# Products that nobody reads, issued by TensorE in five waits of a fused attention and feed-forward kernel

## The chip, the cores and the metric

The kernel runs on one core of a Trainium2 chip. The metric is the device time of one execution, in microseconds (us); smaller is better. A core has five engines with instruction queues of their own: TensorE (PE; its weight loads are listed apart as PEld), VectorE (DVE), ScalarE (ACT), GpSimd (POOL) and SyncE (SP), which here only issues DMAs. The engines wait for each other through semaphores. An engine that is drained has finished everything issued before.

## The reference

Eight batches of 256 tokens with 256 channels go through four layers, each added to its input:

```python
x = x + _L0_xattn_ref(_layernorm(x), ctx_768, ...)   # top-k attention over the context, a state-space layer
x = x + _L0_ffn_ref(_layernorm(x), ...)              # routed leaves q, k, v; attention between tokens; leaves f
x = x + _L1_xattn_ref(_layernorm(x), ctx_768, ...)   # 16-head attention over the context
x = x + _L1_ffn_ref(_layernorm(x), ...)              # mixture of 8 experts, 4 chosen, and a shared part
```

The second layer and the third matter here. In the second, each of the functions q, k, v and f sends a token down a binary tree of depth 8 to one of 256 leaves, and the leaf is a small network of 16 hidden units of its own:

```python
for _ in range(DEPTH):
    logit = jnp.einsum('bsd,bsd->bs', x, nw[node]) + nb[node]
    node = 2 * node + 1 + (logit > 0).astype(jnp.int32)
leaf = node - NN
h = act(jnp.einsum('bsd,bsdl->bsl', x, w1[leaf]) + b1[leaf])
return jnp.einsum('bsl,bsld->bsd', h, w2[leaf]) + b2[leaf]
```

q, k and v read the normalised input; an attention between the 256 tokens of a batch follows, y = xn + att v; and f reads y. All arithmetic on the path of the change is fp32.

## The kernel before

`program` runs six phases one after the other: `first_stage`, `group_products` named "gq" for q, k and v (nf = 3), `token_attention`, `group_products` named "gf" for f (nf = 1), `second_attention` and `moe`. `Core.phase` (L185) closes each: a block ends when every engine is drained and has arrived (the block of gq and gf opens in L1704, that of the attention between tokens in L2173), then the phase's semaphores are cleared (L189), and a second barrier of all engines follows (L190). Nothing of the next phase is issued ahead of it. On each engine the instructions run in the order of the code.

**`group_products`** sorts the tokens by groups of 8 leaves, so that 128 tokens at a time meet the 128 hidden units of a group. TensorE counts the tokens of each group (`count`), ranks them (`rank`) and packs the order in which tiles and groups meet into two words (`words_of`); VectorE works out each token's place; GpSimd writes the tokens to their places in DRAM by 16 indirect DMAs (`place`, L1713); SP loads them back in 16 tiles of 128 (`tile`, L1750), six of them ahead. Each engine reads the two words into registers (`read_words`, L1681) and then runs 47 units: TensorE transposes the tiles (`turn`, L2015 and L2017), forms the hidden units (`hidden`, L2029) and the outputs (`output`, L2039); ScalarE copies the transposed tile and the weights and applies the activation, VectorE masks and adds up. For gq the placing is spread over the routing; for gf it stands alone ahead of the first unit. GpSimd scatters the finished tokens back (`give_back`, L1722) and waits until they are stored.

**`token_attention`** loads q, k and v of four batches ahead (L2180), SP then loads the node weights and biases of f's tree (`nw`, `nb`) and the leaf weights of f, while GpSimd gathers the leaves' biases by indirect DMA (L1583). VectorE adds biases to q, k and v (`complete`, L2285); its queue holds, in this order, the first batch's `complete`, a wait for `nw` and `nb`, two negations of `nb` (L2315), the second batch's `complete` and the first batch's `maximum` (L2252). TensorE transposes q and k (`turn`, L2343) and forms the scores (`scores`, L2361).

**`second_attention`** begins on TensorE with the first batch's keys (`key_product(0, 0)`, L2793, 4 calls of 256 columns), which need only the context; then come the transposed tokens (`x_turned(0)`, L2773), which wait for SP's load, GpSimd's addition and VectorE's normalising of the first batch, and the queries (`query_product`, L2793). After that it goes through the batches in an order written out by hand, with parts of two batches interleaved (scores L2827).

**`moe`** forms, in 4 turns of 512 tokens, gate and up products for 12 units (`gate_up`, L3229: for each of the two matrices 2 calls of 512 columns) and the down products.

`core.ctxT` holds the context transposed, 96 partitions by 2 halves by 2048 columns, fp32, and stays in SBUF from the first stage on. The arguments of `pe.matmul` are the output in PSUM, the stationary operand (its columns become the output's partitions) and the moving operand.

Of the kernel before, what the change touches and what calls it, by code (L numbers as in the profile page):

```python
# [15 lines left out]
P = 128  # L16
B = 8
S = 256
# [1545 lines left out]
        last.then_inc(self.G_ps, 1)  # L1564


class LeafBiases:


# [45 lines left out]
def group_products(core, name, first, nf, leaves, weights, places, rows, beside, gelu=False,  # L1615
# [9 lines left out]
    with ExitStack() as own:  # L1625
# [20 lines left out]
        psX, psH = ([core.ps(own, f"{name}_ps{w}{n}", [P, 512]) for n in range(2)] for w in "XH")  # L1646
        psY = [core.ps(own, f"{name}_psY{n}", [P, 512]) for n in range(3)]
        psZ = core.ps(own, f"{name}_psZ", [P, 512])
# [29 lines left out]
        def read_words(eng, f):  # L1678

            eng.wait_ge(words_in, f + 1)  # L1680
            return [eng.value_load(words[0:1, w, f:f + 1], min_val=0, max_val=(1 << WORD) - 1)  # L1681
                    for w in range(WORDS)]
# [3 lines left out]
        def read_later(eng, found, f, u):  # L1686

            if f == 0 and u == LATER:
                for k in range(1, nf):
                    found.append(read_words(eng, k))  # L1690
# [13 lines left out]
        with nc.Block() as block:  # L1704
# [303 lines left out]
            def _(pe):  # L2008
                def turn(f, t):
                    n = f * NT + t  # L2010
                    pe.wait_ge(tile_in[n % RING], 16 * (n // RING + 1))
                    if n >= 2:
                        pe.wait_ge(x_sb, n - 1)
                    for c in range(DC):
                        pe.transpose(psX[n % 2][:, c * P:(c + 1) * P],  # L2015
                                     xs[n % RING][:, c * P:(c + 1) * P], core.ident[:])
                    pe.transpose(psX[n % 2][:, DC * P:(DC + 1) * P],  # L2017
                                 xs[n % RING][:, leaf_at(first + f):leaf_at(first + f) + 1]
                                 .to_broadcast([P, P]),
                                 core.ident[:]).then_inc(x_ps, 1)  # L2020
# [21 lines left out]
                def count(f):  # L2042
                    if route:
                        pe.wait_ge(route.routed, f + 1)
                    if f == 1:
                        pe.wait_ge(count_in, 1)
                    if f > 1:
                        pe.wait_ge(words_in, f)
                    pe.matmul(psZ[:, 0:NG8], core.ones_bf[:], places.earlier[:, f, NT, :],
                              start=True, stop=True).then_inc(counted, 1)  # L2050

                def rank(f):
                    if f:
                        pe.wait_ge(count_in, f + 1)
                    out = psZ if f else psY[0]
                    pe.matmul(out[:], leaves.tri[:], places.groups[:, f].rearrange("p t g -> p (t g)"),
                              start=True, stop=False)
                    pe.matmul(out[:], core.ones_bf[:],
                              places.earlier[:, f, 0:NT, :].rearrange("p t g -> p (t g)"),
                              start=False, stop=True).then_inc(ranked, 1)  # L2060

                def words_of(f):
                    pe.wait_ge(steps_at, f + 1)
                    if f:
                        pe.wait_ge(slots_in, f + 1)
                    elif route:
                        pe.wait_ge(route.T_sb, B)
                    out = psZ if f else psX[0]
                    for w in range(WORDS):
                        last = pe.matmul(out[0:1, w:w + 1], leaves.bit[:, w:w + 1], step[:, f:f + 1],  # L2070
                                         start=True, stop=True)
                    last.then_inc(words_ps, 1)

                def rank_later(f, u):

                    if f or nf == 1:
                        return
                    if u == 1:
                        words_of(1)
                    if u == 5:  # L2080
                        count(2)
                    if u == 8:
                        rank(2)
                    if u == 15:
                        words_of(2)

                if route:
                    route.pe_turn(pe, 0)
                    for i in range(route.ITEMS + 2):
                        if i < route.ITEMS:  # L2090
                            route.pe_logits(pe, i)
                        if i + 1 < B:
                            route.pe_turn(pe, i + 1)
                        if 1 <= i <= route.ITEMS:
                            route.pe_follow(pe, i - 1)
                        if i >= 2:
                            route.pe_look_up(pe, i - 2)
                        if i == B + 3:
                            count(0)
                            rank(0)  # L2100
                        if i == B + 10:
                            words_of(0)
                        if i == 2 * B + 3:
                            count(1)
                        if i == 2 * B + 5:
                            rank(1)
                else:
                    count(0)
                    rank(0)
                    words_of(0)  # L2110
                found = [read_words(pe, 0)]
                pe.wait_ge(slots_in, 1)
                if route:
# [11 lines left out]
                for n, (f, u) in enumerate(order):  # L2125
                    if u + 3 < NT:
                        turn(f, u + 3)
                    elif u + 3 >= UNITS and f + 1 < nf:
                        turn(f + 1, u + 3 - UNITS)
                    read_later(pe, found, f, u)  # L2130
                    if n + 2 < len(order):
                        groups.append(next_group(pe, found, *order[n + 2], groups[n + 1]))
                        hidden(*order[n + 2], groups[n + 2])
                    output(f, u, groups[n])
                    rank_later(f, u)


def token_attention(core, leaves, weights, places, rows, leaf_i, biases):
# [3 lines left out]
    with ExitStack() as own:  # L2142
        def sb(n, shape, dt=F32):
            return core.sb(own, "t_" + n, shape, dt)
# [8 lines left out]
        p, pT = sb("p", [P, ST, S]), sb("pT", [P, ST, S])  # L2153
# [5 lines left out]
        psL, psF = core.ps(own, "t_psL", [P, 2, S]), core.ps(own, "t_psF", [P, 2, S])  # L2159
# [13 lines left out]
        with nc.Block() as block:  # L2173
# [164 lines left out]
            def _(pe):  # L2338
# [67 lines left out]
                def look_up(b):  # L2406
# [6 lines left out]
                                             leaves.table[:, h, :], start=(h == 0), stop=(h == 1))  # L2413
                    last.then_inc(g_ps, 1)

                for k in range(B + 3):
                    a, b, c, d = k, k - 1, k - 2, k - 3
                    if c == 0:
                        pe.wait_ge(loaded, 16 * 3)
                    if a < B:  # L2420
                        turn(a, 0)
                    if 0 <= c < B:
                        turn_y(c)
                    if a < B:
                        turn(a, 1)
                    if 0 <= d < B:
                        look_up(d)
                    if 0 <= b < B:
                        turn_probs(b)
                    if 0 <= c < B:  # L2430
                        logits(c)
                    if a < B:
                        scores(a)
                    if 0 <= b < B:
                        values(b)
                    if 0 <= c < B:
                        follow(c)
# [49 lines left out]
def second_attention(core, weights, last, ahead):  # L2487
# [7 lines left out]
    with ExitStack() as own:  # L2495
# [16 lines left out]
        psE = core.ps(own, "c_psE", [P, 4, ST, S])  # L2512
# [16 lines left out]
        with nc.Block() as block:  # L2529
# [235 lines left out]
            def _(pe):  # L2765
                def x_turned(b):

                    reached(pe, norm, b)
                    if b:
                        reached(pe, m_sb, b - 1, 1)  # L2770
                    for t in range(ST):
                        for c in range(DC):
                            last = pe.transpose(psY[0][:, c, t * P:(t + 1) * P],  # L2773
                                                xn[:, t, c * P:(c + 1) * P], core.ident[:])
                    last.then_inc(xT_ps.s, 1)
# [31 lines left out]
                def key_product(b, n):  # L2807
                    if n:
                        reached(pe, v_sb, b)
                    elif b > 1:  # L2810
                        reached(pe, t_sb, b - 2, 2)
                    elif b:
                        reached(pe, q_sb, 0, 2)
                    head_product(psY[1 - n], wk, lambda k: core.ctxT[:, k, b * S:(b + 1) * S], n,
                                 k_ps)
# [100 lines left out]

                pe.wait_ge(loaded, 16 * N_LOADS)
                key_product(0, 0)
                x_turned(0)
                query_product(0, 0)  # L2920
                for b in range(B + 1):
                    p, n = b - 1, b + 1
# [468 lines left out]
```

## Time and profile before

| | us |
|---|---|
| median of 3 runs | 1535.3 |
| lowest and highest | 1531.71 and 1540.58 |
| the profiled execution, its own time | 1536.42 |
| its span, first to last instruction | 1534.7 |
| mean granted TensorE clock | 0.896 |
| busy in the span: PE, DVE, ACT, POOL | 1253.1, 897.0, 547.9, 449.4 |

The times within the profile are microseconds from the span's start. A row of the timeline has the start, the busy time of the merged group, the engine, the line, the operation, out<-in by the program's names, the shapes and xN for N instructions; in square brackets stands the idle time before it and what ended that. The granted clock is the share of full speed that TensorE was granted, and has two levels here, 1.00 (2.4 GHz) and 0.50 (1.2 GHz); a value between them is a mean over a stretch. Queues are named by a q at the end (POOLq, SPq): instructions there aren't counted as busy.

### The profile page before, as it was taken

The numbers are of one execution on the slowest core, as the hardware profiler recorded it, in microseconds if no ns is written. First come the engines' busy times: TensorE is split into PE (matmuls) and PEld (weight loads), VectorE is DVE, ScalarE is ACT, GpSimd is POOL, SyncE is SP. The second block draws the span as 40 slices with busy tenths as digits, with TensorE's granted clock in tenths as the row PEclk, the third lists the DMA queues.
The fourth block names the chain that finished last, engine by engine and source line by source line (L and its number), as shares of the span: only waits on it lengthen the run. The fifth ranks groups of instructions, "written<-read, shape, count | busy, mean of one in ns | idle before, by whom it ended". The sixth has DMA issues, their size and how long they took to land. (4 is left out here: it accounts for less than half of the span.)

```text
span 1534.7 us, 24639 instructions
## 1 busy us (share of the span) xinstructions
PE 1253.1 (82%) x7168; PEld 915.7 (60%) x7172; DVE 897.0 (58%) x2579; ACT 547.9 (36%) x1073; POOL 449.4 (29%) x596
## 2 busy tenths in 40 slices
PE   2057799999884797999739558599999969999997
PEld 1056577777664686777528346367777636555554
DVE  7993888998911476676627537345555424454444
ACT  2014356656421225676513246024333421212110
POOL 2045334454544135706455184300110000000000
PEclk9556999999996899999969879679999969999999
DMA  9000000000000634957159162600000000000000
GB/s 268 0 1 1 1 1 1 1 1 1 1 1 3 174 116 128 325 169 256 55 180 310 47 158 73 193 1 1 1 1 1 1 1 1 14 0 14 0 14 14
DMA packets 88197, 97.08 MB, mean 63 GB/s; under 512 B 19656, under 2 KB 72394, under 8 KB 88076
## 3 DMA queue, kind: packets, MB, share of 16 engines
q1 hardware_dynamic: 77324, 70.33, 14.9%
q0 software_dynamic: 10752, 25.27, 5.2%
q8 instruction: 60, 0.98, 0.3%
q14 instruction: 61, 0.50, 0.1%
HBM read 76.60 MB, written 18.96 MB: 62 GB/s over the span
## 5 line engine op out<-in xcount | busy, mean ns | idle before, releaser
L2689 DVE TENSOR_REDUCE c_max<-c_psS 128x4 f32<-128x1024 f32 x64 | 78.5, 1226 | 70.9 <-PE c_psS L2827 70.9
L3158 DVE TENSOR_TENSOR m_act<-m_silu,m_psU 128x512 f32<-128x512 f32 x48 | 33.0, 688 | 124.0 <-ACT m_silu L3089 109.0
L3089 ACT ACTIVATE m_silu<-m_psG 128x512 f32<-128x512 f32 x48 | 28.7, 597 | 215.1 <-PE m_psU L3229 215.1
L2029 PE MATMUL gq_psH<-gq_xT,gq_w 128*128 (+1 forms) x564 | 98.0, 298 | 5.2 <-ACT gq_w L1798 2.7
L2029 PEld LDWEIGHTS gq_psH<-gq_xT,gq_w 128*128 128x128 f32 x564 | 77.7, 198 | 30.8 <-issue 26.2
L3229 PE MATMUL m_psG<-m_xnT,m_gate 128*128 128x512 f32 x192 | 92.3, 603 | 1.2 <-ACT m_xnT L3074 1.2
L2039 PE MATMUL gq_psY<-leaf_w,gq_hT 128*128 (+1 forms) x282 | 88.3, 396 | 3.5 <-DVE gq_hT L1920 3.2
L3229 PE MATMUL m_psU<-m_xnT,m_up 128*128 128x512 f32 x192 | 90.2, 592 | 0.0
L2605 ACT ACTIVATE c_probT<-c_psE 128x2048 f32<-128x2048 f32 x32 | 60.1, 1877 | 82.7 <-PE c_psE L2852 82.7
L1029 PE MATMUL a_psW<-s_tables_a_work 128*32 128x16 f32 x256 | 33.5, 225 | 55.7 <-DVE s_steps_a_film L966 55.7
L2827 PE MATMUL c_psS<-c_kT,c_qT 16*128 16x256 f32 x512 | 75.4, 413 | 1.3 <-ACT c_qT L2598 0.9
L744 DVE MATCH_REPLACE8 s_product_a_rest<-a_top,s_product_a_rest 128x256 f32<-128x256 f32 x192 | 76.1, 409 | 0.0
L1920 DVE SCALAR_TENSOR_TENSOR gq_hT<-gq_xT,unit_leaf,gq_act 128x128 f32<-128x128 f32 x141 | 49.7, 352 | 41.1 <-ACT gq_act L1806 31.5
L3241 PE MATMUL m_psD<-m_down,m_act 128*128 128x256 f32 x256 | 60.9, 381 | 7.1 <-DVE m_acc L3183 7.1
L734 DVE MAX8 a_top<-s_product_a_rest 128x8 f32<-128x256 f32 x192 | 64.9, 410 | 2.3 <-DVE s_product_a_rest L744 0.5
L3183 DVE SCALAR_TENSOR_TENSOR m_acc<-m_psD,m_weight,m_acc 128x256 f32<-128x256 f32 x128 | 53.1, 478 | 22.3 <-PE m_psD L3241 22.3
L1936 DVE TENSOR_TENSOR gq_y<-gq_psY,gq_y 128x256 f32 (+1 forms) x141 | 57.1, 405 | 14.0 <-PE gq_psY L2039 7.7
L3229 PEld LDWEIGHTS m_psU<-m_xnT,m_up 128*128 128x128 f32 x192 | 36.6, 191 | 46.3 <-issue 46.3
L3241 PEld LDWEIGHTS m_psD<-m_down,m_act 128*128 128x128 f32 x256 | 48.1, 190 | 25.6 <-issue 14.2
L1029 PEld LDWEIGHTS a_psW<-s_tables_a_work 128*32 128x32 f32 x256 | 29.8, 167 | 56.1 <-issue 56.1
L1008 PE MATMUL a_psW<-s_tables_a_work,a_w 128*128 128x256 f32 x256 | 60.9, 394 | 2.7 <-ACT s_tables_a_work L646 2.7
L1806 ACT ACTIVATE gq_act<-gq_psH,leaf_b 128x128 f32<-128x128 f32 x141 | 51.3, 364 | 26.6 <-PE gq_psH L2029 21.5
(515 smaller groups left out, 3048.5 us busy)
## 6 DMA issues: line engine op xcount, KB each, us to landing
leaf_w<-in_group_w SPq DMA_DIRECT2D x128, 128.0 KB
leaf_w<-in_group_w SPq DMA_DIRECT2D x64, 256.0 KB
gq_x<-sorted_x_v SPq DMA_DIRECT2D x16, 130.0 KB
gq_x<-sorted_x_k SPq DMA_DIRECT2D x16, 129.5 KB
gq_x<-sorted_x_q SPq DMA_DIRECT2D x16, 129.0 KB
gf_x<-sorted_x_f SPq DMA_DIRECT2D x16, 129.0 KB
a_w<-in_L_xattn_W SPq DMA_DIRECT2D x2, 1024.0 KB, 11.8
t_qkv<-results_q SPq DMA_DIRECT2D x8, 256.0 KB, 3.3
```

The lines of the kernel that those rows point to most:

```text
L734: do.mark(dve.max(top[:, j, 8 * r:8 * r + 8], row_in(r, j)))
L744: last = dve.match_replace(rest[:, j, :], top[:, j, 8 * r:8 * r + 8], row_in(r, j), NEG_TAKEN)
L1008: last = pe.matmul(pW[:, 2 + c // 2 % 2, c % 2, :], w1[:, k, c * P:(c + 1) * P], hT[:, k, :], start=(k == 0), stop=(k == DC - 1))
L1029: pe.matmul(pk[:, d], wr[:, :, d], gr[:, :, :, d], start=True, stop=False)
L1936: dve.tensor_tensor(here, psY[n % 3][:, 0:D], here, ALU.add).then_inc(y_sb, 1)
L2029: last = pe.matmul(psH[n % 2][:, 0:P], w1[n % 3][:, c, :], xT[:, c, bass.ds(g * -P + u * P, P)], start=(c == 0), stop=(c == DC - 1))
L2039: pe.matmul(psY[n % 3][:, 0:D], hT[n % 2][:], weights.w2[:, bass.ds(g * D, D)], start=True, stop=True).then_inc(y_ps, 1)
L2605: act.activation(probT[c][:], psE[:], ACT.Exp, scale=float(DH1) ** -0.5).then_inc(exps.s, 1)
L2689: dve.tensor_reduce(out[:, r:r + 2, :, SUM_ROW], psS[:], AX_X, ALU.max).then_inc(maxes.s, 1)
L2827: last = pe.matmul(psS[:, r, t, :], q[rows, c, t * P:(t + 1) * P], k[rows, c, :], start=True, stop=True)
L3229: last = pe.matmul(o[u % 2][:], w[:, u, c, :], xnT[:, c, :], start=(c == 0), stop=(c == DC - 1))
L3241: last = pe.matmul(psD[:, t, :], act_u[u % 2][:, t * P:(t + 1) * P], down[:, u, :], start=True, stop=True)
```

## The change

A new function issues a number of matrix products of one shape, 128 columns of the context against 512 columns, into a bank of PSUM that is overwritten before anything reads it. It is called in five places: in gf after `words_of(0)` (54 products), at the end of TensorE's list in gq (30) and in gf (22), at the start of its list in the attention between tokens (14), and in the second attention after the first keys (12). The products have no waits of their own and increment no semaphore.

```diff
+def keep_busy(pe, core, out, products):
+
+    for _ in range(products):
+        pe.matmul(out, core.ctxT[:, 0, 0:P], core.ctxT[:, 0, 0:2 * S], start=True, stop=True)
...
                     count(0)
                     rank(0)
                     words_of(0)
+                    keep_busy(pe, core, psH[0][:], 54)
                 found = [read_words(pe, 0)]
                 pe.wait_ge(slots_in, 1)
...
                     output(f, u, groups[n])
                     rank_later(f, u)
+                keep_busy(pe, core, psZ[:], 30 if nf > 1 else 22)
...
                     last.then_inc(g_ps, 1)
 
+                keep_busy(pe, core, psL[:].rearrange("p a s -> p (a s)"), 14)
                 for k in range(B + 3):
                     a, b, c, d = k, k - 1, k - 2, k - 3
...
                 pe.wait_ge(loaded, 16 * N_LOADS)
                 key_product(0, 0)
+                keep_busy(pe, core, psE[:, 0].rearrange("p g s -> p (g s)"), 12)
                 x_turned(0)
                 query_product(0, 0)
```

## Rows read from the trace of the kernel before

**Rows 1.** Page, part 2: granted clock in 40 slices, tenths of full speed.

```profile
PEclk9556999999996899999969879679999969999999
```

**Rows 2.** Stretches: length, each engine's busy time (instructions), granted clock, DMA share, GB/s.

```profile
797.00:800.40 3.40, 2.92 (x12) 2.29 (x12) 1.21 (x3) 1.99 (x6) 2.79 (x3) 0.50 0.71 252
...
872.00:898.00 26.00, 0.00 (x0) 0.00 (x0) 2.69 (x8) 0.72 (x2) 18.60 (x18) 0.50 0.28 91
898.00:902.80 4.80, 4.57 (x20) 3.99 (x20) 0.46 (x3) 2.20 (x5) 3.90 (x3) 0.50 1.11 256
...
969.10:981.30 12.20, 7.79 (x19) 5.60 (x20) 6.31 (x16) 0.60 (x1) 6.34 (x12) 0.50 0.94 274
981.30:984.70 3.40, 2.47 (x15) 1.61 (x14) 0.78 (x1) 0.84 (x2) 0.16 (x1) 1.00 1.19 292
984.70:991.60 6.90, 6.90 (x21) 4.65 (x20) 3.01 (x5) 0.00 (x0) 2.49 (x2) 0.51 0.97 285
...
998.40:1015.50 17.10, 17.10 (x78) 12.18 (x76) 5.70 (x9) 4.64 (x4) 0.92 (x2) 0.50 0.00 1
1015.50:1223.70 208.20, 206.19 (x1814) 145.93 (x1814) 111.15 (x155) 76.57 (x82) 18.35 (x21) 1.00 0.00 1
```

**Rows 3.** Page, part 5: the moe's gate products (count, busy, mean ns).

```profile
L3229 PE MATMUL m_psG<-m_xnT,m_gate 128*128 128x512 f32 x192 | 92.3, 603 | 1.2 <-ACT m_xnT L3074 1.2
```

**Rows 4.** Chain that ended last, in order of time: start, us, what.

```profile
1261.36 3.59 PE m_psG L3229 x4
...
1273.62 1.72 PE m_psG L3229 x4
```

**Rows 5.** Line of the block, gq's end: duration ns, first and last start.

```profile
L1704 PEldq DRAIN  x1: 748/748/748, 758.8 to 758.8; - x1
...
L1704 POOLq DRAIN  x1: 8881/8881/8881, 768.4 to 768.4; - x1
```

**Rows 6.** The same line at gf's end.

```profile
L1704 POOLq DRAIN  x1: 3970/3970/3970, 964.2 to 964.2; - x1
```

**Rows 7.** Timeline from gq's end into the attention between tokens.

```profile
758.17 1.35 PE L2039 MATMUL gq_psY<-leaf_w,gq_hT 128*128 x4 [0.25 <-DVE gq_hT L1920]
...
778.41 0.37 SPq L2180 DMA_DIRECT2D t_qkv<-results_q  x1
...
786.50 1.97 PE L2343 MATMUL t_psQ<-identity,t_qkv 128*128 128x128 f32 x8 [26.98 <-DVE t_qkv L2285]
...
789.25 3.75 PE L2361 MATMUL t_psS<-t_qkT 128*128 128x256 f32 x8 [0.78 <-ACT t_qkT L2210]
...
795.42 0.21 DVE L2315 TENSOR_SCALAR t_nb<-t_nb 128x1 f32<-128x1 f32 x2 [8.97 <-DMA t_nb<-in_L_ffn_f_nb]
...
797.35 0.68 DVE L2252 TENSOR_REDUCE t_max<-t_psS 128x2 f32<-128x512 f32 x1
```

**Rows 8.** Timeline of f's placing and first unit.

```profile
871.72 0.24 PE L2070 MATMUL gf_psX<-gf_step,word_bits 128*1 128x1 f32 x4 [2.39 <-DVE gf_step L1867]
...
898.08 0.69 PE L2015 MATMUL gf_psX<-identity,gf_x 128*128 128x128 f32 x2 [26.11 <-DMA gf_x<-sorted_x_f]
...
904.07 0.35 DVE L1920 SCALAR_TENSOR_TENSOR gf_hT<-gf_xT,unit_leaf,gf_act 128x128 f32<-128x128 f32 x1 [4.08 <-ACT gf_act L1806]
```

**Rows 9.** Timeline of PE, gf's end and the second attention's start.

```profile
953.83 1.41 PE L2039 MATMUL gf_psY<-leaf_w,gf_hT 128*128 x4 [0.19 <-DVE gf_hT L1920]
969.15 3.75 PE L2793 MATMUL c_psY<-ctx_T,c_wk 96*128 96x256 f32 x8 [13.91 <-PEq L190]
976.50 1.11 PE L2773 MATMUL c_psY<-identity,c_xn 128*128 128x128 f32 x4 [3.60 <-DVE c_xn L1235]
978.37 3.44 PE L2793 MATMUL c_psY<-c_xnT,c_wq 128*128 128x256 f32 x8 [0.76 <-ACT c_xnT L2592]
```

## The prediction, made before the change was run

> **What bounds the kernel now.** I read the page's row of granted clocks first, to see where TensorE (PE) runs at half rate [rows 1]. Each digit is a slice of 38.4 us. It is 9 in most slices, and falls in the three places that this change touches: the 21st (the attention between tokens), the 23rd and 24th (f's placing) and the 26th and 27th (the second attention's start). Then I cut those places into stretches [rows 2]; the reader is to see in each row PE's busy time beside its clock, because a half clock costs only where PE is busy and somebody waits for it. Then the timeline around each wait, for who ends it [rows 7 to 9]. In all of them PE is the engine that waits: 27.0 us for the first tokens' q, k and v, 26.1 us for f's sorted tokens, 13.9 us for the barrier ahead of the second attention. The products are to be put into those idle times. The question is only whether they fit.
>
> **The price of one product.** `keep_busy` multiplies 128 columns of `ctxT` by 512 columns, fp32, 96 rows. The nearest rows are the moe's gate products, also fp32, 512 columns. In the code gate_up issues 2 for each of 12 units and 4 turns, 96 calls, and the view by line counts 192 MATMUL records [rows 3]: a call is two records. In the chain of waits four records (two calls) take 1.72 us once the moe runs at full clock [rows 4]. So one call takes **0.86 us**. The 96 rows make no difference: the key products, 96 rows and 256 columns, are 4 calls in 8 records and take 3.75 us at half clock [rows 2, 9], 0.94 a call with its start-up, that is 1.9 for 512 columns and about half of it at full clock. At the half clock I use twice 0.86, 1.72.
>
> Against this stands a rule of the Trainium skill: TensorE: Matmul & The Clock Gate, Back-to-back issue gap, gives an isolated 512-column product at full clock 512/2.4 + 2.5 ns, 0.216 us; an estimate from that page has the 54 products last 11.7 us, and they would fit. The trace doesn't agree: its call takes four times that, 0.86 us, and the measurement decides.
>
> **What it adds, wait by wait.** Nothing is removed; nothing on another engine or queue is added. The 132 calls are 528 more PE instructions, whose weight loads run beside the products as the moe's do.
>
> *Between gq and the attention (30, then 14).* PE's last product ends at 758.17 + 1.35 = 759.5 [rows 7]. The phase ends in a barrier, and PE arrives at it by a DRAIN that lasts 0.748 us from 758.8, so until that last product has ended [rows 5]: an engine with products in flight hasn't arrived. GpSimd's own DRAIN ends at 768.4 + 8.9 = 777.3, which is now the last. 30 products last 25.8 us, so PE arrives at 785.3, **8.0 us** later than GpSimd. Everything behind the barrier moves by that: SP's fetches (first at 778.41), GpSimd's gathers, the loading of f's weights. Then the 14 products run from 786.4 (778.4 + 8.0) for 12.0 us to 798.5, and the first transposes stand behind them. I cost these at nothing: transposes and scores took 6.5 us even at half clock (786.50 to 793.0), so they end by 805.0, and their reader, VectorE's maximum, is queued behind a load of biases and started at 797.35, now 805.35 [rows 7]. If that cover were gone they would cost 12.0 less the 8.1 us that transposes wait anyway after the barrier, 3.9. The warm clock gives back part of the stretch 797.0 to 800.4, where PE was busy 2.92 us at 0.50 [rows 2]: at most 1.5, I take 1.0. Sum **+7.0**, bounds +6.5 (all 1.5) and +11.9 (nothing given back, no cover).
>
> *f's placing (54).* PE's last products of words_of end at 872.0 and the first transpose starts at 898.08, when the first sorted tile lands [rows 8]. 54 products last 46.4 us at full clock. PE starts them at half clock (it was 0.50 from 872 on [rows 2]); at the other dense start, 898.0, it stayed at 0.50 until 902.8 [rows 2], 4.8 us, in which products at half rate lose 2.4. 48.8 us from 872.0 is 920.8: the first transpose starts 22.7 us late. Behind it are queued every tile's transposes and hidden products; ScalarE's first copy and SP's seventh tile wait for them. GpSimd's scatter of tokens and its bias adds don't, so the tiles are long there. Given back: the 4.57 us that PE was busy at 0.50 would be 2.3 [rows 2]; part lies under ScalarE's copies and its table load before VectorE's first product at 904.07 [rows 8], so I take 1.4. Sum **+21.3**; bounds 46.4 - 26.1 - 2.3 = +18.0 (full clock from the first product, all given back) and 46.4 + 4.8 - 26.1 = +25.1 (twice the cold start, nothing back).
>
> *After gf (22) and in the second attention (12).* The loop's last product ends at 953.83 + 1.41 = 955.2 [rows 9]; 22 products last 18.9, so PE arrives at 974.1, where GpSimd's DRAIN ended at 964.2 + 4.0 = 968.2 [rows 6]: the barrier is **6.0** later. The key product then starts at 975.1, at full clock 2.0 instead of 3.75 us; 12 products last 10.3; x_turned can start at 987.4. Its input ended PE's wait at 976.50 and would now be there at 982.5; so PE's queue sets it, 10.9 after 976.50. Back comes half of the transposes' and queries' 1.11 + 3.44 us, about 1.9 with start-ups [rows 9]. Behind it come two half-clock stretches with PE busy throughout, 6.9 and 17.1 us [rows 2]: at full clock they would give 3.4 and 8.6. But each began after the clock had been full (at 1.00 from 981.3 to 984.7, ahead of the first [rows 2]), so being warm at the start doesn't say that they vanish. I take the first and not the second, 3.5. Sum 10.9 - 1.9 - 3.5 = **+5.5**, bounds -3.0 (all 12.0 given back) and +10.9 (nothing).
>
> **Sum.** 7.0 + 21.3 + 5.5 = **+33.8 us**, bounds +21.5 and +47.9. The profiled execution took 1536.4 us (span 1534.7 and 1.7 around it): 1570.2. It lay 1.1 above the median of the runs, 1535.3, so 1569 is my number for a median.
>
> **Rivals.**
> - *A product is half as long or less (faster).* At 0.43 us 54 last 23.3, under 26.1; 30 last 12.9 under 17.8; 14 last 6.0 under 8.1; 22 last 9.5 under 13.0; 12 end at 976.3, before the input. Then only the returns are left: 1.0, 1.4 and 5.4, so 1536.4 - 7.8 = 1528.6. It decides at 26.1/54 = 0.48 us a product. For it: 0.43 is the mean step of one record. Against: two records a call, in the gate's count and the key's [rows 3, 9]. Chance 0.04. The figure of the Trainium skill (TensorE: Matmul & The Clock Gate, Back-to-back issue gap) lies under that point; the trace's rows don't.
> - *The clock then holds through the whole first batch of the second attention.* The third term is -3.0 instead of 5.5: +25.3, 1562. For it: from 1015.5 the same products hold it at 1.00 for 208 us [rows 2]. Against: it was lost twice in just this batch. Chance 0.20.
> - *The products don't lift the clock.* Those in f's wait start at half clock; all at 1.72 us last 92.9, so +66.8, nothing returned; with 7.0 and 9.0 it is +83, 1619. For it: 96 rows for 3.75 us left it at 0.50. Against: after its first four gate records at 3.59 us the moe runs at 1.72 [rows 4]. Chance 0.05.
> - *The barrier doesn't wait for products.* PE runs 44 products from 759.5 to 797.4 beside it; scores, at full clock some 3.8 us, end by 801.2, 3.8 after the maximum's 797.35; the second attention loses 1.0 less: 3.8 + 21.3 + 4.5 = +29.6, 1566. Against: the DRAIN rows [rows 5]. Chance 0.05.
>
> **Numbers.** The forecast keeps 0.66. The second and fourth rivals lie inside the bounds; bounds widened a little by the runs' own scatter (1531.7 to 1540.6) give 1555 to 1585, which leaves out the first and third rivals and the tails, under 0.2. A measurement here tells about 0.5%, 7.7 us, from no change; the first rival sits on that edge, so faster 0.03, same 0.02, slower 0.95.
>
> **What would show it.** Right: keep_busy groups of 108 records some 46 to 49 us long in f's wait, with no idle time on PE before the first transpose; PE's DRAIN after GpSimd's at both gq's and gf's end; VectorE's maximum still behind the bias load. Wrong: 54 products in under 26 us; the DRAIN ending before the products; a second attention whose first batch (now 982.7 to 1015.5) is at 1.00 throughout.

## The result, and the profile after

The changed kernel took 1570.02 us (median of 10 runs, 1566.26 to 1581.45), the kernel before 1536.52 in the same comparison (10 runs, 1531.71 to 1543.57): a ratio of 1.0218, 95% interval [1.0191, 1.0245]. The forecast was 1569 in a range of 1555 to 1585. The profiled execution took 1571.73 us, its span 1570.0, that is 35.3 more than before's 1534.7; the forecast for it was +33.8. The profile of run 7, in the experiments, is of an execution in the slower state that some executions show (1547.18 us, where that run's median is 1531.63), and no reading rests on it.

The mean granted clock rose from 0.896 to 0.925 while the time grew. The page's clock row, in slices of 39.3 us, answers to [rows 1]: of the slices that stood low, the 21st (then 6), 26th (6) and 27th (7), the 21st and 26th read 9 now, the 27th 8, and f's wait, begun cold, is the 8 of the 23rd.

```profile
PEclk9556899999986999999999899989999969999999
```

The view by line groups the new instructions: out<-in, count, busy time, mean ns of one. A call is two records, as [rows 3] had it, and at full clock a record takes 0.43 us (25.9 us for 60): 0.86 a call.

```profile
L1570 PE MATMUL gf_psH<-ctx_T 96*128 96x512 f32 x108 | 49.9, 626 | 0.0
L1570 PE MATMUL gq_psZ<-ctx_T 96*128 96x512 f32 x60 | 25.9, 592 | 0.0
...
L1570 PE MATMUL gf_psZ<-ctx_T 96*128 96x512 f32 x44 | 19.0, 592 | 0.0
...
L1570 PE MATMUL t_psL<-ctx_T 96*128 96x512 f32 x28 | 12.3, 595 | 1.2 <-PEq L190 1.2
L1570 PE MATMUL c_psE<-ctx_T 96*128 96x512 f32 x24 | 10.5, 592 | 0.0
```

The view of the block's own line (L1710 now) shows who arrives last at the two barriers: kind of instruction, count, durations in ns, first and last start in us. At gq's end GpSimd's DRAIN ends at 766.8 + 8.9 = 775.7 and TensorE's at 775.9 + 7.9 = 783.8; at gf's end it is 999.2 and 1005.1. In [rows 5] TensorE's took 0.748 us and was long over when GpSimd's ended.

```profile
L1710 POOLq DRAIN  x1: 8881/8881/8881, 766.8 to 766.8; - x1
L1710 PEldq DRAIN  x1: 7888/7888/7888, 775.9 to 775.9; - x1
...
L1710 POOLq DRAIN  x1: 3970/3970/3970, 995.2 to 995.2; - x1
L1710 PEldq DRAIN  x1: 7890/7890/7890, 997.2 to 997.2; - x1
```

The timeline, with its lines for [rows 7 to 9]. In the attention between tokens the 14 products last until 797.2; transposes and scores follow at once, and VectorE's first maximum (803.81) still starts where the bias load lets it (801.89), 18.9 us after SP's first fetch as before. In f the 54 products run from 880.41 to 930.15 without a gap, and the first transpose stands right behind them. In the second attention the 22 end at 1005.1, one barrier ahead of the first fetch; x_turned's input is normalised by 1013.2, and its transposes start at 1018.19, when the 12 are through.

```profile
784.90 0.37 SPq L2188 DMA_DIRECT2D t_qkv<-results_q  x1
784.95 12.26 PE L1570 MATMUL t_psL<-ctx_T 96*128 96x512 f32 x28 [1.22 <-PEq L190]
797.04 1.04 PE L2351 MATMUL t_psQ<-identity,t_qkv 128*128 128x128 f32 x8
798.91 1.97 PE L2369 MATMUL t_psS<-t_qkT 128*128 128x256 f32 x8 [0.83 <-ACT t_qkT L2218]
801.89 0.21 DVE L2323 TENSOR_SCALAR t_nb<-t_nb 128x1 f32<-128x1 f32 x2 [8.87 <-DMA t_nb<-in_L_ffn_f_nb]
803.81 0.68 DVE L2260 TENSOR_REDUCE t_max<-t_psS 128x2 f32<-128x512 f32 x1
...
880.24 0.24 PE L2076 MATMUL gf_psX<-gf_step,word_bits 128*1 128x1 f32 x4 [2.21 <-DVE gf_step L1873]
880.41 5.49 PE L1570 MATMUL gf_psH<-ctx_T 96*128 96x512 f32 x6
...
930.15 0.38 PE L2021 MATMUL gf_psX<-identity,gf_x 128*128 128x128 f32 x2
934.81 0.35 DVE L1926 SCALAR_TENSOR_TENSOR gf_hT<-gf_xT,unit_leaf,gf_act 128x128 f32<-128x128 f32 x1 [24.31 <-ACT gf_act L1812]
...
986.05 19.05 PE L1570 MATMUL gf_psZ<-ctx_T 96*128 96x512 f32 x44
1006.04 5.02 SPq L2542 DMA_DIRECT2D c_found<-results_f  x8
1006.09 1.97 PE L2802 MATMUL c_psY<-ctx_T,c_wk 96*128 96x256 f32 x8 [0.99 <-PEq L190]
1007.89 10.46 PE L1570 MATMUL c_psE<-ctx_T 96*128 96x512 f32 x24
1012.47 0.73 DVE L1235 TENSOR_SCALAR c_xn<-x_tokens,c_mean_var,c_rstd 128x256 f32<-128x256 f32 x2 [1.33 <-POOL c_rstd L204]
1018.19 0.60 PE L2782 MATMUL c_psY<-identity,c_xn 128*128 128x128 f32 x4
1019.55 1.99 PE L2802 MATMUL c_psY<-c_xnT,c_wq 128*128 128x256 f32 x8 [0.76 <-ACT c_xnT L2601]
...
1033.89 1.12 PE L2849 MATMUL c_psY<-identity,c_max 128*128 128x128 f32 x4 [1.33 <-DVE c_max L2698]
```

(The row of 880.41 comes from a view that ends at 885, so it holds the first 6 of f's 108 records.) The stretches, with the columns of [rows 2]: f's products began at 0.50 and reached 1.00 after 6.6 us; and the first batch of the second attention, begun warm, fell to 0.50 at 1033.8, as a wait of 1.33 us for the maxima ended (last row above), and stayed there for 10.2 us, with PE busy in 10.11 of them.

```profile
805.10:812.00 6.90, 5.31 (x14) 4.13 (x15) 2.76 (x3) 1.64 (x6) 5.38 (x6) 0.51 0.37 114
880.40:887.00 6.60, 6.60 (x12) 2.83 (x9) 2.81 (x8) 0.72 (x2) 3.36 (x4) 0.50 0.14 51
887.00:930.10 43.10, 43.10 (x101) 18.95 (x100) 0.46 (x3) 0.00 (x0) 34.88 (x28) 1.00 0.47 102
1018.20:1033.80 15.60, 12.68 (x69) 8.83 (x67) 6.89 (x8) 3.56 (x6) 2.50 (x3) 1.00 0.85 240
1033.80:1044.00 10.20, 10.11 (x47) 7.71 (x48) 3.18 (x4) 2.47 (x2) 0.00 (x0) 0.50 0.00 0
```

**Where the 35.3 us went.** The table cuts each profiled execution at the starts of the same instructions (the last products of gq and gf at their ends) and gives the length of each stretch before, then the difference to it. "f alone" and the other three names are the first four runs of the next section: f's 54 products alone, the 30 and 14 alone, the 22 and 12 alone, and all five calls with smaller counts.

| stretch (us) | before | after | f alone | gq, attention | gf, second | fitted |
|---|---|---|---|---|---|---|
| PE's last product of gq to SP's first fetch | 18.88 | +8.04 | 0.01 | +8.04 | 0.01 | -0.01 |
| to the first maximum | 18.94 | -0.03 | -0.57 | -0.26 | 0.34 | -0.81 |
| to words_of of f | 74.38 | +2.05 | 2.52 | 2.11 | 2.08 | -0.01 |
| to f's first transpose | 26.35 | +23.56 | 22.09 | 1.32 | 1.21 | 0.37 |
| to VectorE's first product | 5.99 | -1.34 | -1.33 | -0.16 | -0.11 | -0.29 |
| to PE's last product of gf | 51.17 | 0.23 | 0.09 | 1.88 | 1.65 | 0.02 |
| to SP's fetch of f's results | 13.87 | +5.96 | 0.00 | 0.00 | 5.96 | 0.04 |
| to x_turned | 7.40 | +4.75 | -0.20 | -0.20 | 4.75 | 1.72 |
| to the first scores | 6.24 | -1.96 | 0.00 | 0.12 | -1.95 | 0.35 |
| to the second batch's scores (first batch) | 36.88 | -6.61 | 0.00 | 0.00 | -7.68 | 1.73 |
| to the eighth batch's scores | 182.78 | 0.00 | 0.00 | 0.00 | 4.92 | 0.00 |
| to the moe's first transposes | 55.83 | 2.07 | -0.02 | 0.23 | 1.19 | -0.07 |
| to the last store of the output | 272.56 | 0.13 | 0.00 | -0.06 | -0.02 | -0.02 |
| sum | | +36.85 | 22.51 | 13.01 | 12.34 | 3.02 |

Ahead of gq's last product the profiled execution was 1.5 us shorter than before's, so 36.85 - 1.5 is the 35.3 of the spans.

### The profile page after: what moved, and what is told of

Same layout as the page of the kernel before. It is cut to its first block and busy times, and to the rows that moved or that the text cites. A ratio compares the mean times of both kernels' runs of the same rounds, so it can differ in the third digit from the quotient of the medians.

```text
span 1570.0 us, 25167 instructions
## 1 busy us (share of the span) xinstructions
PE 1360.1 (87%) x7432; PEld 960.3 (61%) x7436; DVE 897.1 (57%) x2579; ACT 547.7 (35%) x1073; POOL 449.0 (29%) x596
## 5 line engine op out<-in xcount | busy, mean ns | idle before, releaser
L1926 DVE SCALAR_TENSOR_TENSOR gq_hT<-gq_xT,unit_leaf,gq_act 128x128 f32<-128x128 f32 x141 | 49.7, 353 | 42.2 <-ACT gq_act L1812 33.1
```

## Experiments

**The theory**: the products are too long for their waits. A call of 0.86 us, times its count, is more than the wait, and the rest, with what a barrier adds, delays whatever stands behind it. **The first rival**: the loss goes by the number of calls or instructions, not by their length. **The second**: it lies elsewhere (clock lost later, a transfer pushed aside), so that the parts don't add up. Where the products fit, a further question is whether a warm TensorE gives anything back. Each run was timed against the kernel before on the same chip; that kernel itself measured 1536.5 to 1540.3 us in the five comparisons, 0.24% apart. Each diff leaves out `keep_busy` itself, which every run against the kernel before adds.

**1 to 4: each part alone, and all parts fitted.**

*f alone*, of the five calls only:

```diff
+                    keep_busy(pe, core, psH[0][:], 54)
```

> Only the 54 products in f's placing, the other four places as before the change. Theory (the products outlast the wait, 0.86 us each): PE starts f's first tile 46.4 to 49 us after words_of instead of 26.4, 1.3 us come back at f's start, so +21 to +23 us on the kernel before, ratio about 1.0145. Rival (the five places add up only together, through the barriers and the clock in the second attention, and f's part alone is hidden): under +5 us.

*gq and attention*, only:

```diff
+                if nf > 1:
+                    keep_busy(pe, core, psZ[:], 30)
...
+                keep_busy(pe, core, psL[:].rearrange("p a s -> p (a s)"), 14)
```

> Only the 30 products at gq's end and the 14 at the attention's start. Theory: the barrier 8.0 us late, the 14 products hidden behind the bias load, and the attention itself 0 to 2 us longer (in the changed kernel's trace the clock fell at 804.9, in the wait behind the first scores): +8 to +10 us, ratio about 1.006. The prediction's own term was +7.0, with 1.0 us given back. Rival (the barrier doesn't wait for PE, or both groups are paid in full): +4 us, or +8.0 and 4.1 more on the path, +12.

*gf and second*, only:

```diff
+                if nf == 1:
+                    keep_busy(pe, core, psZ[:], 22)
...
+                keep_busy(pe, core, psE[:, 0].rearrange("p g s -> p (g s)"), 12)
```

> Only the 22 products at gf's end and the 12 after the first keys. Theory: the barrier 6.0 us late, x_turned another 4.8, given back 1.9 up to the first scores and 3 to 8 in the first batch: +1 to +6 us, within noise or just above it, ratio about 1.002. Rival (nothing comes back from the clock): +9 to +11 us, ratio 1.0065.

*fitted*, against the changed kernel:

```diff
-                    keep_busy(pe, core, psH[0][:], 54)
+                    keep_busy(pe, core, psH[0][:], 27)
...
-                keep_busy(pe, core, psZ[:], 30 if nf > 1 else 22)
+                keep_busy(pe, core, psZ[:], 20 if nf > 1 else 14)
...
-                keep_busy(pe, core, psL[:].rearrange("p a s -> p (a s)"), 14)
+                keep_busy(pe, core, psL[:].rearrange("p a s -> p (a s)"), 9)
...
-                keep_busy(pe, core, psE[:, 0].rearrange("p g s -> p (g s)"), 12)
+                keep_busy(pe, core, psE[:, 0].rearrange("p g s -> p (g s)"), 6)
```

> All five places, with counts that fit the waits at 0.86 us each: 27 in f's placing, 20 and 14 at the ends of gq and gf, 9 at the attention's start, 6 after the first keys. Theory (the loss is the overrun alone): the delays of 8.0, 23.5, 6.0 and 4.8 us are gone, the returns stay (1.3 at f's start, 1.9 and up to 6.6 in the second attention; the attention between -1 and +2): -5 to -10 us, about 1528. Rival (the products cost something by being there, beyond their length, or the returns hang on the longer warm stretch): 1536 or slower.

Measured: f alone 1560.28 us, ratio 1.0127 [1.0075, 1.0179]; gq and attention 1547.45, 1.0046 [1.0020, 1.0072]; gf and second 1541.68, 1.0015 [0.9986, 1.0043]; fitted 1536.61, 0.9961 [0.9932, 0.9991]; the kernel before 1540.28 beside all four. The parts add up to 1.27 + 0.46 + 0.15 = 1.88%, against 2.18% for the whole, within the intervals: the second rival has nothing to explain. In the table above each part shows its own stall and no other's: 22.09 in f, 8.04 at gq's barrier, 5.96 and 4.75 at gf's barrier and x_turned. The sums of the three columns come to 47.9 us against the whole's 36.9, because other rows move from one execution to the next, and each column carries its own: about 2 us ahead of words_of in all three, some 1.8 in gf's units in two, and 4.92 in the later batches in one. With 33 to 50% fewer products in each place the kernel is no longer slower. It gained 3.7 us between the medians and 6.0 by the ratio, where 5 to 10 were expected; but in its profile neither the queries nor the first batch were shorter than before (+0.35 and +1.73), so where that gain lies isn't shown.

In the fitted version's profile the clock that the fewer products had kept up was lost again at x_turned. The timeline and the stretches of its second attention, around x_turned:

```profile
967.05 1.97 PE L2802 MATMUL c_psY<-ctx_T,c_wk 96*128 96x256 f32 x8 [1.93 <-PEq L190]
968.86 5.31 PE L1570 MATMUL c_psE<-ctx_T 96*128 96x512 f32 x12
976.12 1.12 PE L2782 MATMUL c_psY<-identity,c_xn 128*128 128x128 f32 x4 [1.96 <-DVE c_xn L1235]
```

```profile
974.30:976.10 1.80, 0.00 (x0) 0.00 (x0) 0.73 (x2) 0.00 (x0) 1.43 (x5) 1.00 1.04 333
976.10:993.10 17.00, 15.29 (x42) 10.31 (x43) 5.48 (x10) 1.44 (x3) 6.08 (x8) 0.50 1.07 283
```

The 6 products ended at 974.2, PE stood for 1.96 us, and the clock was 0.50 from 976.1 on; the transposes take 1.12 us as they did cold [rows 9], against 0.60 in the changed kernel.

**5: the same 132 calls, half as wide.** The number of calls and records stays, 256 columns instead of 512, against the changed kernel:

```diff
-        pe.matmul(out, core.ctxT[:, 0, 0:P], core.ctxT[:, 0, 0:2 * S], start=True, stop=True)
+        pe.matmul(out[:, 0:S], core.ctxT[:, 0, 0:P], core.ctxT[:, 0, 0:S], start=True, stop=True)
```

> The changed kernel with the same 132 calls in the same five places, each on 256 columns instead of 512. Theory (a product costs by its columns, 0.86 us for 512, so 0.43 here): 54 last 23 to 26 us in a wait of 26.4, 30 last 12.9 of 17.8, 22 last 9.5 of 13, 14 last 6.0 of 8.1, 12 last 5.2 of 5.4; nothing is delayed, so -8 to +1 us on the kernel before. Rival (a call has a price of its own, whatever its width: instructions, weight loads, waits of its queue): +15 us or more.

Measured: 1538.73 us against 1539.1, ratio 1.0008 [0.9979, 1.0038]. Its groups by line, its DRAIN at gq's end, and its timeline in f:

```profile
L1570 PE MATMUL gf_psH<-ctx_T 96*128 96x256 f32 x108 | 26.9, 417 | 0.0
...
L1570 PE MATMUL gq_psZ<-ctx_T 96*128 96x256 f32 x60 | 13.1, 379 | 0.0
```

```profile
L1710 PEldq DRAIN  x1: 4050/4050/4050, 769.2 to 769.2; - x1
L1710 POOLq DRAIN  x1: 8881/8881/8881, 769.2 to 769.2; - x1
```

```profile
875.51 26.95 PE L1570 MATMUL gf_psH<-ctx_T 96*128 96x256 f32 x108
902.30 0.38 PE L2021 MATMUL gf_psX<-identity,gf_x 128*128 128x128 f32 x2
```

60 records last 13.1 us, so half the columns last half as long, and TensorE's DRAIN ends (773.3) before GpSimd's (778.1): no stall. In f the first transpose stands 0.60 us later behind words_of than before, instead of 23.56. Only x_turned is late, by 2.49 us instead of 4.75 at 512 columns: the keys and the first of its 12 products ran at half clock there (0.50 from 971.1 to 977.9). The first rival falls: 528 more instructions cost nothing that the timing can tell when they nearly fit.

**6 to 8: where the kernel could gain.** *Tight*: counts that end shortly ahead of what is waited for, against the kernel before:

```diff
+                    keep_busy(pe, core, psH[0][:], 27)
...
+                if nf == 1:
+                    keep_busy(pe, core, psZ[:], 15)
...
+                keep_busy(pe, core, psE[:, 0].rearrange("p g s -> p (g s)"), 8)
```

> Products only where something came back, and without a gap behind them: 27 in f's placing, 15 at gf's end, 8 after the first keys (6 ended 2.0 us before their successor in the fitted kernel and the clock fell in that gap); none at gq's end and in the attention. Theory (what counts is that the products reach up to their successor without passing it): x_turned starts within 1 us of before, its queries run at full clock, the first batch of the second attention is 3 to 8 us shorter: -5 to -10 us. Rival (the clock in the first batch is lost anyway, by its own waits): -1 to -3 us.

*Tight with shift*: these, and one product in the second attention's wait ahead of the first transposed maxima, `shift_turned(0, 0)`:

```diff
+                    if b == 0:
+                        keep_busy(pe, core, psE[:, 1].rearrange("p g s -> p (g s)"), 1)
```

> The tight kernel and one more product (0.86 us) in the first batch of the second attention, in the wait of 1.33 us ahead of the first transposed maxima, behind which the clock fell in the changed kernel and in the one before. Theory (the clock falls for that wait): no half-clock stretch in the first batch, 4 to 5 us less than the tight kernel. Rival (the wait isn't the cause, the 16-row products around it are): as the tight kernel, or 0.5 us slower.

*With the moe*: all of these, and three ahead of the moe's first transposes:

```diff
+                keep_busy(pe, core, psG[0][:], 3)
                 transposes(0)
```

> The kernel with the product in the wait of the first batch, and 3 products at the moe's start, in PE's wait of 6.8 us for the first normalised tokens (at half clock 3 x 1.72 = 5.2 us). Theory: the moe's first transposes (1.94 us) and first gate products (3.59 us for four records) run at full clock, 2 to 3 us less than without them. Rival (three products don't lift the clock, or pass the wait): 0 to +1 us.

Measured: tight 1537.39 us, 0.9982 [0.9951, 1.0012]; with shift 1531.63, 0.9967 [0.9946, 0.9989]; with the moe 1530.5, 0.9947 [0.9919, 0.9976], the lowest ratio of the study. Tight gained 1.7 us between the medians and 2.8 by the ratio where 5 to 10 were expected, which is what its rival had: in its profile the queries gave back 1.96, x_turned was 1.32 late, and the first batch took 36.88 us as before. The trace doesn't bear out the reason given for the product ahead of the maxima: in the last run the clock fell 20.6 us after x_turned, behind that product. In the last run the moe's stretch was 2.47 us shorter, which looked like the three products there: the clock was at 1.00 before its first gate products.

**9 and 10: is it the moe's products?** *The moe's three alone*, against the kernel before:

```diff
+                keep_busy(pe, core, psG[0][:], 3)
                 transposes(0)
```

> None of the five calls; only 3 of the same products (512 columns) at the start of the moe's list, ahead of its first transposes, where TensorE waits 20 us or more for the first tokens. If the clock at the moe's start is what the 2.5 us came from that the moe lost in the run that had these 3 products beside three other calls: the granted clock reads 1.00 before the first transposes, the chain's first gate records are no longer 3.59 us for four, and the stretch from the moe's first transpose to the last DMA of out is 2.0 to 2.5 us below the 272.6 of the kernel before; ratio about 0.998, which the timing alone can hardly tell from 1. Rival (the 2.5 us came from elsewhere, or three products are too few when the engine stood still before them): the stretch stays at 272.6 within 0.3.

*f's 27 and the moe's three*:

```diff
+                    keep_busy(pe, core, psH[0][:], 27)
...
+                keep_busy(pe, core, psG[0][:], 3)
```

> Only 27 products in f's wait and 3 at the moe's start; none at the end of gq or gf, none in the attention between tokens, none in the second attention. If the gain of the best run so far (0.995) came from the clock in the second attention's first batch, this one is without it: 0.998, by the moe's 2.5 us and less than 0.5 us in f, where 27 products at half clock and then at full end shortly before the sorted tokens come. Rival (the second attention's calls give back nothing that lasts over the runs): the same ratio as that run, 0.995, within its interval.

Measured: 1540.34 us, 1.0009 [0.9990, 1.0027], and 1539.24, 1.0011 [0.9986, 1.0035], against 1537.17. The moe's stretch was 272.56 + 0.24 and + 0.12. The timeline of PE at the moe's start, of run 8 (first fence) and of run 9 (second):

```profile
1250.02 4.86 PE L1570 MATMUL m_psG<-ctx_T 96*128 96x512 f32 x6 [1.71 <-PEq L190]
1255.03 1.09 PE L3219 MATMUL m_psX<-identity,m_xn 128*128 128x128 f32 x8
1257.31 1.98 PE L3241 MATMUL m_psG<-m_xnT,m_gate 128*128 128x512 f32 x4 [1.20 <-ACT m_xnT L3086]
```

```profile
1258.73 2.81 PE L1570 MATMUL m_psG<-ctx_T 96*128 96x512 f32 x6 [1.71 <-PEq L190]
1263.73 1.70 PE L3213 MATMUL m_psX<-identity,m_xn 128*128 128x128 f32 x8 [2.19 <-DVE m_xn L1235]
1266.63 3.78 PE L3235 MATMUL m_psG<-m_xnT,m_gate 128*128 128x512 f32 x4 [1.20 <-ACT m_xnT L3080]
```

In the second the three products ran at full clock (2.81 us), and yet the first gate records took 3.78 us: the clock fell 0.3 us after the transposes began. In the first they ran mostly at half clock, and the clock rose before the transposes. So the three products can't be counted on: in three of the four profiles with them nothing came back.

**11 and 12: is it the second attention's?** *Second alone*, nine products, against the kernel before:

```diff
+                keep_busy(pe, core, psE[:, 0].rearrange("p g s -> p (g s)"), 8)
...
+                    if b == 0:
+                        keep_busy(pe, core, psE[:, 1].rearrange("p g s -> p (g s)"), 1)
```

> Only the second attention's calls: 8 products after the first keys and 1 before the first transposed maxima; nothing in f, at the two barriers, in the attention between tokens or at the moe's start. The calls in f and at the moe's start alone measured 1.0011. If what made the best run 0.5% faster lies in the second attention: 0.995, with x_turned about 1.3 us late, first scores 2.0 us sooner after it, and a first batch shorter by 5 us or more in the trace. Rival (the first batch goes by chance, and the 0.5% was a draw of runs): 0.998 to 1.002, and a first batch of any length between the 29.2 and 44.5 us seen so far.

*Again*: run 8's kernel, no line changed.

> The best version again, unchanged: 27 products in f's wait, 15 at gf's end, 8 after the first keys, 1 before the first transposed maxima, 3 at the moe's start. It measured 0.9947 [0.9919, 0.9976]. If that is a property of the kernel: again below 0.998, and a first batch below 36.9 us. Rival (a draw): an interval that holds 1. The 3 products at the moe's start alone didn't lift the clock there, so the moe's stretch may be 272.6 us again.

Measured: second alone 1530.05 us, 0.9956 [0.9929, 0.9983]; again 1536.38, 0.9965 [0.9931, 1.0000]; the kernel before 1538.58. Nine products in the second attention alone are as fast, within the intervals, as the whole set of run 8. The four timings with these nine lie at 0.9947, 0.9956, 0.9965 and 0.9967 (by the medians alone 0.9944, 0.9945, 0.9986 and 0.9951); the two without any there (9 and 10) at 1.0009 and 1.0011; 8 without the ninth (6) at 0.9982, whose interval holds 1. So the nine are enough for a gain, of 0.4%, and the calls in f and at the moe's start alone give none. Whether the ninth product does anything stays open, as the fitted kernel, with 6 products there and no ninth, measured 0.9961. Run 12 leaves its own question open too: its ratio is below 0.998 and its first batch took 31.12 us, but its interval reaches 1. In run 11 x_turned came 3.70 us late, not the 1.3 expected, as the keys and the first products ran at half clock. In the profile of run 11, by stretches, the clock reached 1.00 during the 8 products (972.2 to 979.7) and stayed there through the first batch, which took 26.15 us instead of 36.88:

```profile
956.50:973.40 16.90, 4.73 (x10) 3.48 (x11) 2.88 (x5) 0.00 (x0) 4.39 (x6) 0.50 0.32 102
973.60:979.60 6.00, 6.00 (x15) 2.61 (x14) 2.43 (x7) 0.00 (x0) 4.23 (x9) 1.00 0.95 282
979.60:1010.20 30.60, 27.28 (x197) 18.53 (x195) 15.12 (x22) 9.35 (x12) 5.45 (x7) 1.00 0.50 133
1010.20:1120.00 109.80, 109.80 (x957) 77.75 (x956) 60.47 (x87) 39.87 (x42) 12.77 (x14) 1.00 0.00 1
```

One profile isn't the average. With products after the first keys the first batch took, in eight profiles (all but run 7's), 26.15, 29.20, 30.27, 31.11, 31.12, 36.88, 36.89 and 38.61 us (mean 32.5); without them 36.9 four times and 40.74 (mean 37.7). Some of it is given back later: in three of the eight the clock then fell once or twice between the second batch and the eighth, for +1.68, +4.92 and +6.60 (1.7 for each of the eight). That leaves 37.7 - 32.5 - 1.7 = 3.5 us, where the timings have 5 to 8. The three profiles with the nine products (26.15, 31.11 and 31.12, mean 29.5, of which +1.68 and +6.60 went again, 2.8 for each) leave 5.4 by the same sum, but executions as few and as scattered as these can't settle its size.

## Why the prediction came out as it did, step by step

- **The price of a product**, 0.86 us and two records: measured 25.9/30 = 0.86, and 19.0/22 at gf's end. The estimate from the Trainium skill (TensorE: Matmul & The Clock Gate, Back-to-back issue gap) was 11.7 us for the 54; they took 49.7. Another page of the Trainium skill (FP8 and Floating Point Precision, TensorE Precision Notes) has a true fp32 product pass through the array four times; an estimate from it, 4 x 512 columns at 2.4 GHz, is 0.85 us, and the trace agrees with its 0.86. The rival of a product half as long is what run 5 built: there little is lost (x_turned 2.49 us late), and nothing gained (1.0008), where that rival had 7.8 us of returns.
- **gq's barrier**, +8.0: 8.04, and the same alone. TensorE's DRAIN ends after GpSimd's, so the rival of a barrier that doesn't wait falls. **The 14 products hidden**: -0.03; cover was the bias load, as expected.
- **1.0 given back in the attention**: missed. By the first row of the stretches after, the clock fell at 805.1 for 6.9 us, where before it was at 0.50 for 3.4 [rows 2]. The +2.05 to words_of isn't the change's either: runs without the 14 products have 2.52 and 2.08 there, and runs 9 to 11 2.3 to 2.7. The profiled execution of before was a short one in this stretch.
- **f's wait**, +22.7: 23.56, and 22.09 alone. The cold start was mis-sized: 6.6 us at 0.50 instead of 4.8, which costs 3.3 instead of 2.4, and the products took 49.7 us, just over the 46 to 49 named as a sign. **Given back**, -1.4: -1.34. The clock rose to 1.00 inside the products, against the rival that they don't lift it. (That rival's 1619 says "nothing returned" but still contains returns of 1.0 and 1.9; without them it is 1622.)
- **gf's barrier**, +6.0: 5.96. **x_turned**, +4.9 more: 4.75. **The queries**, -1.9: -1.96.
- **The first batch**, -3.5: the term that was mis-sized most, -6.61 (and -7.68 in the part alone). One half-clock stretch of 10.2 us was left where before there were two, of 6.9 and 17.1. The rival that the clock holds through the whole batch didn't come about here (0.50 from 1033.8 on); it did in run 11. The prediction argued from two stretches of one execution; the runs show a length that varies between executions, from 26 to 39 us, and what decides it stays open.
- **Nothing later**: +2.07 ahead of the moe, which came without the calls at the barriers and in the two attentions too (2.03 in run 10).

The sum, +33.8, is close to the +35.3 because the misses offset each other: +3.05 in the attention, +1.15 over f's stretches (22.45 against 21.3), -3.4 in the second attention (+2.14 against 5.5) and +2.2 behind it, less the 1.5 ahead of gq's end. The four stalls were each sized within 1 us; that the whole came out within 1.5 us is luck.

## What to carry to other kernels

Price a filler product from a row of the same type and width, and count its records: an fp32 product of 512 columns is two records here and takes 0.86 us at full clock. Then compare the sum with the wait itself, from the engine's last product to the releaser's arrival, and stop short of it, above all ahead of a barrier, where the products delay every engine. A clock that was warm at the start of a stretch gave back that start here (1.34 us in f, 1.96 at the queries); what it returns further on has to be timed over many runs, since one profile may show the same stretch 10 us shorter or 2 us longer.

## What the runs showed of the hardware that wasn't expected

- TensorE's DRAIN behind the products took 7.89 us whether 44 records (22 calls) or 60 lay ahead of it, and 4.05 us with records half as long: some 18 records of 0.43 us (25.9/60), and as many of 0.22 (13.1/60). That looks as if its queue had been read that far ahead, whatever the length of a record; the arrival at the barrier follows the last product all the same.
- The clock fell with PE busy throughout: in run 11 at 1120.3, at the end of a stretch at 1.00 in which PE was busy 109.80 of 109.80 us (last row of run 11's stretches), and it was back at 1123.7. In the changed kernel it fell at 1033.8, 15.6 us behind x_turned, as the wait of 1.33 us ended, and stayed at 0.50 with PE busy 10.11 of 10.20 us; in run 11 the same batch, with that wait mostly filled by the ninth product, ran at 1.00 from its start to its end. But in run 8 the wait was filled as well, and the clock fell 5.2 us behind the ninth product. Why it falls in one execution and not in another stays open.
